# Second sort of an edge list: one packed value per edge, 50 columns a step, chains in pairs, counts shared

**Profiler page.** How to read it: one execution, slowest core, us unless ns; L and a number is a source line. 1 busy time by engine, 2 the same in 40 slices (tenths; PEclk the granted TensorE clock), 3 DMA queues, 4 the chain that set the end, 5 groups by cost and what they waited for, 6 DMA issues and landing times.

```text
span 1378.6 us, 21694 instructions
## 1 busy us (share of the span) xinstructions
PE 1254.9 (91%) x9350; PEld 735.8 (53%) x9350; DVE 910.0 (66%) x1327; ACT 327.5 (24%) x701; POOL 9.4 (1%) x20
## 2 busy tenths in 40 slices
PE   3766557789999999999999999999999999999997
PEld 2633545545655555555555555555555555555555
DVE  8999999965446566564756656566554756656555
ACT  0500348835531111111112111111111112111112
POOL 2000000000000000000000000000000000000000
PEclk9678989999999999999999999999999999999998
DMA  3000000021100000000000000000000000000100
GB/s 116 2 1 8 2 1 1 2 70 46 35 1 1 1 1 1 0 1 1 1 1 1 1 1 1 0 1 1 1 1 1 1 1 1 1 1 1 48 22 26
DMA packets 11989, 13.98 MB, mean 10 GB/s; under 512 B 2006, under 2 KB 10486, under 8 KB 11510
## 3 DMA queue, kind: packets, MB, share of 16 engines
q1 hardware_dynamic: 10520, 11.99, 2.7%
q10 hardware_dynamic: 1374, 0.61, 0.2%
HBM read 7.70 MB, written 4.89 MB: 9 GB/s over the span
## 4 chain that ended last, share of the span: by engine, by line
PE 64%; DVE 10%; ACT 2%; issue 2%; DVEq 0%
PE psum L871 49%; PE psum L919 7%; PE psum L929 7%; DVE work L1219 1%; DVE work L1260 1%; DVE work L1239 1%; DVE work L1232 1%; DVE state L1262 1%; DVE agg L1212 1%; ACT work L1062 1%; DVE parts L1264 1%; DVE work L1217 1%; DVE work L1229 1%; PE psum L883 0%; ACT work L1017 0%
## 5 line engine op out<-in xcount | busy, mean ns | idle before, releaser
L871 PE MATMUL psum<-adj,parts 128*128 128x512 f16 (+3 forms) x4508 | 876.5, 351 | 3.8 <-PEq L674 2.1
L871 PEld LDWEIGHTS psum<-adj,parts 128*128 128x128 f16 x4508 | 437.0, 98 | 388.8 <-issue 4.5
L1062 ACT ACTIVATE work<-work 128x512 f32<-128x512 f32 (+2 forms) x85 | 49.2, 579 | 581.9 <-DVE work L1239 581.9
L1212 DVE TENSOR_TENSOR agg<-psum,rdeg 128x512 f32<-128x512 f32 (+3 forms) x85 | 52.4, 616 | 193.1 <-PE psum L871 191.5
L1057 ACT ACTIVATE work<-psum,b_col,gelu_scale 128x512 f32<-128x512 f32 (+2 forms) x170 | 113.9, 720 | 239.6 <-PE psum L919 239.6
L1232 DVE SCALAR_TENSOR_TENSOR work<-work,mlp_scale 128x512 f16<-128x512 f32 (+2 forms) x170 | 117.0, 688 | 6.0
L929 PEld LDWEIGHTS psum<-w_half,work 128*128 128x128 f16 x1800 | 107.3, 98 | 22.0 <-issue 7.1
L919 PE MATMUL psum<-work,w_half 128*128 128x512 f16 (+2 forms) x510 | 111.5, 355 | 7.8 <-DVE work L1219 7.0
L929 PE MATMUL psum<-w_half,work 128*128 128x128 f16 x1800 | 114.9, 220 | 2.9 <-DVE work L1232 2.2
L1229 DVE TENSOR_SCALAR work<-work,mlp_scale 128x512 f16<-128x512 f32 (+2 forms) x170 | 76.4, 449 | 61.1 <-PE psum L929 38.9
L1239 DVE SCALAR_TENSOR_TENSOR work<-psum,out_unscale,rows 128x512 f32<-128x512 f32 (+2 forms) x85 | 58.1, 684 | 45.9 <-PE psum L929 45.9
(11 more groups left out here) (164 smaller groups left out, 725.0 us busy)
## 6 DMA issues: line engine op xcount, KB each, us to landing
x_scratch<-parts SPq DMA_DIRECT2D x1, 1600.0 KB, 5.2
parts<-x_scratch SPq DMA_DIRECT2D x1, 1600.0 KB, 6.6
rdeg<-rdeg_scratch SPq DMA_DIRECT2D x1, 1568.0 KB, 7.5
work<-x_scratch SPq DMA_DIRECT2D x4, 256.0 KB, 2.8
x_scratch<-work SPq DMA_DIRECT2D x4, 256.0 KB, 2.0
work<-x_scratch SPq DMA_DIRECT2D x3, 192.0 KB, 2.4
x_scratch<-work SPq DMA_DIRECT2D x3, 192.0 KB, 1.8
state<-in_L_gnn_W SPq DMA_DIRECT2D x2, 128.0 KB, 2.1
```

Of the source, the lines that this page charges most:

```text
L871: last = nc.tensor.matmul(bank_of(n)[:, 0:width(c)], parts[:, at:at + D], adj[:, k * NP + cols(c).start:k * NP + cols(c).stop], start=(k = ...
```

**Old kernel.**

| | us |
|---|---|
| median of three runs (1378.48 to 1380.32) | 1379.04 |
| the profiled execution's own time | 1380.3 |
| its span in the profile | 1378.6 |
| PE busy in the span | 1254.9 |
| DVE busy in the span | 910.0 |
| ACT busy in the span | 327.5 |

**Task.**

```python
msgs = feature[src]
h = jax.ops.segment_sum(msgs, dst, num_segments=N_NODES)      # layer 0
...
agg = jax.ops.segment_sum(h[src], dst, num_segments=N) / deg  # layer 1, 12 times
diff = jnp.tanh(jax.nn.gelu(agg @ W1 + b1, approximate=False) @ W2 + b2)
h = h + (diff - decay * h) * dt
```

**Patch.** It touches the second sort and, through the shared helpers, the order of the first sort's counts.
- The dummy column of each group goes: `C2 = GROUPS * KT` is 650, a step is 50 columns, and DVE no longer clears `key_a` and `mid16`.
- The two groups of a step stand side by side in pairs of columns instead of one behind the other (`second_columns`, `chain_2`).
- `low` and `mid` are packed into the bits of one f16 number, `code16 = (low + 8) * 128 + mid`, written as an int16. `values` and `place_rows` then carry one value instead of two, and the table has 25 x 32 columns in two banks. After the sort, ACT copies the table once (`tab_code`, two instructions), and DVE takes it apart with three small instructions.
- `counts` goes through the steps once. Each step adds to the first chain's two banks with `tri` and to the second chain's with `eye`; when the first chain's banks have been copied to `v[0]`, one product of the copy with `eye` adds them to the second chain's. This order holds for both sorts.

```diff
-        C2 = GROUPS * (KT + 1)
-        U1, U2 = 2 * GROUPS, 2 * (KT + 1)
+        C2 = GROUPS * KT
+        U1, U2 = 2 * GROUPS, 2 * KT
...
+        def chain_2(step, chain, half):
+            return pairs(step, CLASSES)[:, PAIR2[half]:PAIR2[half + 1], :, chain]
...
+        def second_columns(v, lo, hi):
+            return v.rearrange("p (i k c) -> p i c k", k=KT, c=2)[:, lo // 2:hi // 2, :, :]
...
-        PAIR1, PAIR2 = (0, 7, 13), (0, 7, 13)
+        PAIR1, PAIR2 = (0, 7, 13), (0, 13, KT)
...
-        TAB1 = ((6, 0, 9), (7, 9, 18), (0, 18, GROUPS))
-        TAB2 = ((0, 0, 8), (1, 8, 16), (2, 16, 24), (3, 24, KT))
-        USES1, USES2 = U1, 2 * KT
+        TAB1 = ((6, 0, 10), (7, 10, 20), (0, 20, GROUPS))
+        TAB2 = ((0, 0, 16), (1, 16, KT))
+        CODE0 = 1024
+        USES1, USES2 = U1, U2
...
                 for g, (b, lo, hi) in enumerate(TAB2):
                     act.wait_ge(q_used, STEPS_2 * USES2)
-                    sorted_of = ps[b][:, 0:(hi - lo) * 2 * CLASSES].rearrange("p (k v j) -> p k v j", v=2, j=CLASSES)
-                    for v, (tab, shift) in enumerate(((tab_low, 0.0), (tab_mid, -1.0))):
-                        nc.scalar.activation(tab[:, lo * CLASSES:hi * CLASSES].rearrange("p (k j) -> p k j", j=CLASSES),
-                                             sorted_of[:, :, v, :], ACT.Copy, bias=shift).then_inc(q_tabc, 1)
+                    nc.scalar.activation(tab_code[:, lo * CLASSES:hi * CLASSES], ps[b][:, 0:(hi - lo) * CLASSES], ACT.Copy)\
+                        .then_inc(q_tabc, 1)
...
-                link(nc.vector.memset(key_a, 0.0))
-                nc.vector.memset(mid16, 0.0).then_inc(q_key, 1)
-                dve.wait_ge(q_key, 1)
...
-                link(nc.vector.scalar_tensor_tensor(low16, key16, -float(P), key_a, ALU.mult, ALU.add))
                 for lo, hi in ((0, 4), (4, 8), (8, 13)):
...
                 dve.wait_ge(q_oh, STEPS_2)
-                values(class_oh, class_val, C2, CLASSES, (low16, mid16), q_val)
+                link(nc.vector.scalar_tensor_tensor(key_low, key16, -float(P), key_a, ALU.mult, ALU.add))
+                link(nc.vector.scalar_tensor_tensor(code16.bitcast(I16), key_low, float(P), mid16, ALU.mult, ALU.add))
+                values(class_oh, class_val, C2, CLASSES, (code16,), q_val)
...
-                dve.wait_ge(q_tabc, 2 * len(TAB2))
+                dve.wait_ge(q_tabc, len(TAB2))
+                link(nc.vector.tensor_scalar(tab_high.bitcast(I16), tab_code.bitcast(I16), 0x7F80, None, ALU.bitwise_and))
+                link(nc.vector.scalar_tensor_tensor(tab_mid, tab_code.bitcast(I16), -1.0, tab_high.bitcast(I16),
+                                                    ALU.add, ALU.subtract))
+                link(nc.vector.tensor_scalar(tab_low, tab_high.bitcast(I16), 1.0 / P, -float(CODE0 // P), ALU.mult, ALU.add))
...
-                def counts(oh, steps, n, banks, cut, s_oh, s_base):
...
+                def counts(oh, steps, n, banks, v, places, s_oh, s_base, s_basec):
+                    for i in range(steps):
+                        pe.wait_ge(s_oh, i + 1)
+                        step = oh[:, i * n:(i + 1) * n]
                         for half in range(2):
+                            for ch in range(2):
+                                last = nc.tensor.matmul(places_in(banks[0][half], places, half), tri, places(step, ch, half),
+                                                        start=(i == 0 and ch == 0), stop=(i == steps - 1 and ch == 1))
+                            if i == steps - 1:
+                                last.then_inc(s_base, 1)
+                            if i == 0 and half == 0:
                                 pe.wait_ge(s_eye, 1)
+                            nc.tensor.matmul(places_in(banks[1][half], places, half), eye, places(step, 0, half),
+                                             start=(i == 0), stop=False)
+                    for half in range(2):
+                        pe.wait_ge(s_basec, half + 1)
+                        nc.tensor.matmul(places_in(banks[1][half], places, half), eye, places(v, 0, half),
+                                         start=False, stop=True).then_inc(s_base, 1)
...
-                        if u % (KT + 1) < KT:
-                            place_rows(i, u // (KT + 1), u % (KT + 1), u, i * U2 + u, row_oh2, class_val, CLASSES, C2,
-                                       TAB2, q_used)
+                        place_rows(i, u % 2, u // 2, u, i * U2 + u, row_oh2, class_val, CLASSES, C2, TAB2, q_used, 1)
```

More of the change, by code:

```diff
@@ L11 @@
 I32 = mybir.dt.int32
+I16 = mybir.dt.int16
 P = 128
@@ L169, in graph_layers_kernel @@
         key_a, key_e, key_q = (in_rdeg(C2) for _ in range(3))
-        key16, low16, mid16 = (in_rdeg(C2, F16) for _ in range(3))
+        key_low = key_e
+        key16, code16, mid16 = (in_rdeg(C2, F16) for _ in range(3))
         v2.append(rdeg[:, 0:V2N // 2].bitcast(F16))
@@ L195, in graph_layers_kernel @@
         class_oh = in_adj(C2 * CLASSES, F16)
-        class_val = in_adj(2 * C2 * CLASSES, F16)
+        class_val = in_adj(C2 * CLASSES, F16)
         RING2 = 2
@@ L221, in over_places, with chain_1 @@
             return v.rearrange("p (u o t) -> p u o t", o=1, t=2).broadcast_to([P, u, n, 2])
+        def chain_1(step, chain, half):
+            a, b = 2 * (13 * chain + PAIR1[half]) * KT, 2 * (13 * chain + PAIR1[half + 1]) * KT
+            return step[:, a:b]
+        def chain_2(step, chain, half):
+            return pairs(step, CLASSES)[:, PAIR2[half]:PAIR2[half + 1], :, chain]
         def edge_rows(dram, tile):
@@ L228, in edge_rows, with sorted_1, places_in @@
                 yield dram[full * EC:E].rearrange("(o c) -> o c", o=1), tile[full:full + 1, 0:E - full * EC]
+        def second_columns(v, lo, hi):
+            return v.rearrange("p (i k c) -> p i c k", k=KT, c=2)[:, lo // 2:hi // 2, :, :]
+        def sorted_1(bank, lo, hi, value):
+            return ps[bank][:, 0:(hi - lo) * 2 * KT].rearrange("p (i c v k) -> p i c v k", c=2, v=2, k=KT)[:, :, :, value, :]
+        def places_in(bank, places, half):
+            if places is chain_1:
+                return ps[bank][:, 0:2 * (PAIR1[half + 1] - PAIR1[half]) * KT]
+            n = PAIR2[half + 1] - PAIR2[half]
+            return ps[bank][:, 0:n * CLASSES].rearrange("p (u n) -> p u n", u=n)
         s_edges, s_w, s_fill, s_iota, s_id, s_const = (sem("s_edges"), sem("s_w"), sem("s_fill"), sem("s_iota"),
@@ L340, in copy_base @@
                             act.wait_ge(s_base, 2 * chain + half + 1)
-                            lo, hi = cut[half] * 2 * n, cut[half + 1] * 2 * n
-                            nc.scalar.activation(v[:, chain * cut[2] * 2 * n + lo:chain * cut[2] * 2 * n + hi],
-                                                 ps[banks[chain][half]][:, 0:hi - lo], ACT.Copy).then_inc(s_basec, 1)
+                            nc.scalar.activation(places(v, chain, half), places_in(banks[chain][half], places, half),
+                                                 ACT.Copy).then_inc(s_basec, 1)
                 def copy_rank(table, g, u, rank, s_rank, s_rankc):
@@ L437, in values @@
                     for v, values16 in enumerate(v16):
-                        for half in range(2):
-                            a, b = half * columns // 2, (half + 1) * columns // 2
+                        for a, b in ((0, columns // 4 * 2), (columns // 4 * 2, columns)):
                             nc.vector.tensor_tensor(pairs(val[:, (v * columns + a) * n:(v * columns + b) * n], n),
@@ L502, in _ @@
                 dve.wait_ge(p_taba, len(TAB1))
-                link(nc.vector.scalar_tensor_tensor(key_a, key_a, float(CLASSES * P // 2), key_e, ALU.add, ALU.add))
-                link(nc.vector.tensor_scalar(key_q, key_a, 1.0 / P, -(P - 1) / (2.0 * P), ALU.mult, ALU.add))
+                low0 = CODE0 // P
+                link(nc.vector.scalar_tensor_tensor(key_a, key_a, float(CLASSES * P // 2 + low0), key_e, ALU.add, ALU.add))
+                link(nc.vector.tensor_scalar(key_q, key_a, 1.0 / P, -(P - 1) / (2.0 * P) - low0 / P, ALU.mult, ALU.add))
                 link(nc.vector.tensor_scalar(key16, key_q, RE, -RE, ALU.add, ALU.add))
-                link(nc.vector.scalar_tensor_tensor(low16, key16, -float(P), key_a, ALU.mult, ALU.add))
                 for lo, hi in ((0, 4), (4, 8), (8, 13)):
@@ L549, in _ @@
                 pe.wait_ge(s_tri, 1)
-                def counts(oh, steps, n, banks, cut, s_oh, s_base):
-                    for chain in range(2):
+                def counts(oh, steps, n, banks, v, places, s_oh, s_base, s_basec):
+                    for i in range(steps):
+                        pe.wait_ge(s_oh, i + 1)
+                        step = oh[:, i * n:(i + 1) * n]
                         for half in range(2):
[L555 to L565, removed]
-                                pe.wait_ge(s_eye, 1)
[L567 to L571, removed]
@@ L614, in _ @@
```

(9 more changed lines are left out.)

29 lines of the change are left out of this document (14 added, 15 removed).

**Effect.** The kernel now needs 0.98% less time.

The changed kernel takes 1366.19 us (median of four runs, 1364.4 to 1367.45) against 1379.68 beside it: a ratio of 0.9902, 95% interval 0.9885 to 0.9919. The forecast was 1366.4.

The account below looks back on a forecast made before the run. VectorE (DVE) was taken to bound the second sort and the following loop; its terms summed to -12.6 us, from the median 1379.04 to 1366.4 us, own range 1364 to 1369 (0.86), 8-in-10 range 1363.5 to 1371.

Parts of the forecast that it names:

- The bound: Second sort: what VectorE does is the path; every us leaving its list leaves the time, unless something it awaits arrives later.
- the ten terms: VectorE's path through the second sort: savings and costs priced part by part, from -11.84 us (values) to +2.3 us (table).
- Does PE keep up: Second sort's counts: run from 78.1 to 93.4 without a gap, base ready at 95.0, 3.4 us before VectorE asks.
- Rival 1: Second sort's counts late at 0.82 ns a column throughout; VectorE waits 7.7 us; 1374.1 us; chance 0.08.
- rival 2: Second sort's counts: stepped reading and low clock multiply to 1.64 ns a column; VectorE waits 33 us; about 1400 us; chance 0.02.
- the contradiction: TensorE's ranks matmuls: the skill's cacheline note would make their stepped reading free; the trace shows 0.82 ns a column, half pace.
- Unpacking: Three new VectorE instructions of 800 columns on the table after the second sort: +2.3 us, bounds +1.0 to +3.2.
- the sum of -13.1: Alternative total in us, with the two tensor_scalars on the table at about 0.37 us each by the skill's figures.
- Clearing: Start of the second sort: two clearing instructions go, VectorE starts near 71.06; -0.5 us, between 0 and -0.75.
- the key: Second sort's key: 650 columns instead of 676, -0.1 us, and L506 leaves this place, -0.95 us.
- The 1 us set aside for the clock in the loop: Range allowance of about 1 us either way for where TensorE's clock rises in the loop after 187 us.

Follow-up runs that it names:

- The first two experiments: Changed kernel with the second sort's counts in the former bank-by-bank order: 1374.23 us; kernel before with only the new counts order: 1379.03 us.
- the old order: Changed kernel with the second sort's counts put back to each of four accumulations over all steps in turn: 1374.23 us.

**Why the prediction was right.**

*The bound.* VectorE's list was the path in every stretch of the earlier trace rows, and each instruction that left or shrank was paid out at its own duration: eight of the ten terms came within 0.15 us. The first two experiments show why a sum over VectorE's list could be trusted: it holds as long as what VectorE waits for is early, and the counts' order is what kept it early.

*Does PE keep up.* The counts were expected from 78.1 to 93.4 and the base at 95.0; they ran from 77.99 to 93.7 and the base was there at 95.24. TensorE started at clock 0.50, as in the earlier trace rows, and was at full clock 4 us later:

```profile
78.00:82.00 4.00, 4.00 (x13) 1.78 (x14) 4.00 (x2) 0.00 (x0) 0.00 (x0) 0.51 0.00 0
82.00:93.40 11.40, 11.40 (x66) 6.16 (x65) 11.30 (x5) 0.32 (x1) 0.00 (x0) 1.00 0.00 0
```

Rival 1 (1374.1) lies by chance beside what the old order gives, 1374.2: its wait was 7.7 us and the old order's is 9.4, and its reason, dearer columns throughout, didn't come. In the second row 66 matmuls, 11 steps of 2400 stepped columns, take 11.40 us, about 0.43 ns a column, so rival 2 had no ground. The Trainium skill's cacheline note on the page "SBUF — State Buffer" (under Door 1) says that of `chain_2`'s pattern, and the trace agrees with it there; for the ranks the contradiction stands.

*Unpacking* was the one mis-sized term: 1.83 instead of 2.3 us. The two tensor_scalars took 0.37 us each, not 0.60; I had gone by L505, which reads f32. The Trainium skill's tier table ("VectorE: DVE Perf Modes") had it right: its figures gave 0.37, and the sum of -13.1 that was made with them is what the loop's start shows. The scalar_tensor_tensor between them took 0.99 for 800 elements, near the pace of L503 with f32 operands (0.86 for 676).

*Clearing* gave 0.2 us more, as VectorE starts right behind TensorE's last placing (70.82 to 70.85), and the key 0.14 less, mostly since the gap of 0.1 ahead of the one-hots, which I had taken out with L506, stayed.

*The number.* That the median came within 0.2 us of the forecast is luck. The medians lie 13.5 us apart where the sum had 12.6, and the sum started from 1379.04 where the median is 1379.68; the two misses, 0.9 and 0.6 us, nearly cancel. What the sum can be held to is the loop's start: 12.6 forecast, 13.1 measured.

*Not foreseen.* The 1 us set aside for the clock in the loop was too small: there are two entries, a cold one costs up to 1.4 us in the loop and 1.5 to 2.9 us in layer 0, and an execution may have none, one or both.

**What to carry to other kernels.**

When one engine's list is the path, price an edit instruction by instruction, and then look for the clearance of everything that engine waits for; an edit that shortens the list by more than the smallest clearance needs a second edit on the engine that it will wait for, and each of the two alone can measure as little or nothing (here -3.6 and +1.0 us of -13.1 at the loop's start). Before a single profile's difference is explained, compare the kernels at fixed points of the program: what differs behind the last changed instruction needs an account of its own. Work that leaves a path is worth only the distance to the chain that ends next.

**What the runs showed of the hardware.**

- TensorE's clock at the loop's start and at layer 0's entry differs between executions of one kernel: 1.00 or 0.50 in the first 2 us of layer 0 with the same instructions ahead of it. Together the two cost 2.8 to 4.1 us of 1366 in the profiles that had both cold, and the runs of one kernel spread over 2 to 4 us.
- Placing 50 matmuls a step in steps of 3.4 us, TensorE was granted 0.50 with 32 moving columns and 1.00 with 64, over 20 us; in another kernel with 64 columns it was 1.00 over the same 20 us and 0.50 later, so the columns alone don't settle it.
- ScalarE's copies into every second f16 element took longer than dense ones: 0.64 us for 416 columns against 0.54 for 448 before. They had 3.1 us of cover.
